# Output projection and wide layer in one stage, with the wide layer's weights cast ahead

**Trace summary.** One profiled execution on the slowest core, in us unless ns is written; L12 is line 12 of the kernel. 1 busy time (PEld: TensorE's weight loads), 2 busy tenths in 40 slices (PEclk: granted clock), 3 DMA queues, 4 the chain that ended last, 5 costly groups with the idle time before them and its releaser, 6 DMA issues. The chain is left out here.

```text
span 2916.9 us, 36056 instructions; the slowest of 8 cores (2901.2 to 2916.9 us)
## 1 busy us (share of the span) xinstructions
PE 2481.7 (85%) x11664; PEld 1117.5 (38%) x11664; DVE 1145.9 (39%) x1477; ACT 815.9 (28%) x1380; POOL 715.1 (25%) x519
## 2 busy tenths in 40 slices
PE   5999999989999999999556665479999597999994
PEld 2444344424444444443233333134444243444441
DVE  1002100058888888887545544011211221121132
ACT  0010000017777777777333333000000100000011
POOL 1232333350000000000242333243222133322233
PEclk9999999979999999999788788699999798999997
DMA  9866866641101000000443444995444889644487
GB/s 281 237 151 180 254 199 190 209 105 28 28 28 28 28 6 6 7 8 5 146 173 148 162 175 185 308 308 169 142 151 151 275 285 305 195 146 150 150 267 269
DMA packets 183380, 454.84 MB, mean 156 GB/s; under 512 B 11793, under 2 KB 20129, under 8 KB 170017
## 3 DMA queue, kind: packets, MB, share of 16 engines
q1 hardware_dynamic: 177010, 407.97, 44.2%
q10 hardware_dynamic: 6192, 44.57, 4.3%
HBM read 376.46 MB, written 67.63 MB: 152 GB/s over the span
## 5 line engine op out<-in xcount | busy, mean ns | idle before, releaser
L29 PE MATMUL pf<-wbf,x2T 128*128 128x512 bf16 x4096 | 940.5, 387 | 130.9 <-POOL wbf L882 126.8
L29 PEld LDWEIGHTS pf<-wbf,x2T 128*128 128x128 bf16 x4096 | 403.7, 99 | 647.0 <-issue 188.8
L460 DVE TENSOR_REDUCE racc<-sS 128x1 f32<-128x1024 f32 x512 | 611.7, 1222 | 69.7 <-PE sS L29 59.6
L504 ACT ACTIVATE probs<-rb 128x512 bf16<-128x512 f32 x1024 | 547.1, 599 | 165.1 <-PE rb L29 164.3
L882 POOL CAST wbf<-wst 128x1024 bf16<-128x1024 f32 x320 | 338.7, 1063 | 718.3 <-PE pf L29 483.3
L946 DVE TENSOR_TENSOR r<-pf,r 128x512 bf16<-128x512 f32 x128 | 86.0, 672 | 853.7 <-PE pf L29 850.2
L29 PE MATMUL pp<-OT,w_bf 128*128 128x512 bf16 x1536 | 361.5, 388 | 45.6 <-DVE w_bf L199 39.3
L29 PE MATMUL rb<-qe,kTa 128*128 128x512 bf16 x1024 | 320.4, 379 | 47.4 <-ACT probs L504 46.0
L29 PE MATMUL sS<-kTa,qm 128*128 128x512 bf16 x1024 | 312.2, 388 | 21.5 <-DVE racc L460 13.9
L29 PE MATMUL a<-probs,V 128*128 128x512 bf16 x1024 | 288.6, 379 | 0.2 <-ACT probs L504 0.2
L139 POOL CAST OT<-xstg 128x2048 bf16<-128x2048 f32 x96 | 181.7, 1893 | 411.4 <-PE pp L29 252.7
(11 more groups left out here) (67 smaller groups left out, 1079.0 us busy)
## 6 DMA issues: line engine op xcount, KB each, us to landing
wst<-wbT SPq DMA_DIRECT2D x320, 512.0 KB, 4.8
xstg<-xrot SPq DMA_DIRECT2D x96, 1024.0 KB, 7.3
xt<-xrow SPq DMA_DIRECT2D x16, 2048.0 KB, 11.7
out<-ost ACTq DMA_DIRECT2D x32, 1024.0 KB, 11.6
x2T_d<-x2t SPq DMA_DIRECT2D x16, 1024.0 KB, 3.9
x2r_d<-xr SPq DMA_DIRECT2D x16, 1024.0 KB, 6.8
x2T<-x2T_d SPq DMA_DIRECT2D x32, 512.0 KB, 10.3
V<-wkT SPq DMA_DIRECT2D x8, 1024.0 KB, 19.6
```

Of the source, the lines that this page charges most:

```text
L29: return pe.matmul(o, l, r, start=st, stop=sp, skip_group_check=True)
L460: dve.reduce_max(racc[:, (q % 2) * 8 + c:(q % 2) * 8 + c + 1], S[i % 2][:], AX.X, negate=True).then_inc(s_sr, 1)
L504: act.activation(probs[s % 7][:, k * WE:k * WE + WE], R[(s * WE2 + k) % NE][:], AF.Exp).then_inc(s_exp, 1)
```

**Starting point.**

- median of 3 runs (lowest to highest): 2940.74 us (2918.84 to 3056.15)
- the profiled execution's own time, and its span: 2918.52 us, 2916.9 us
- mean granted TensorE clock, all cores: 0.935 to 0.942
- busy: TensorE matmul, VectorE, ScalarE, GpSimd: 2481.7, 1145.9, 815.9, 715.1 us
- read from and written to HBM: 376.46 MB, 67.63 MB

**Task.**

```python
# attention (8 heads of 64), scores and softmax over 4096 keys
qk = (x @ Wqk_w.T + Wqk_b).reshape(b, n, H, E, 2)
v = (x @ Wv_w.T + Wv_b).reshape(b, n, H, E)
attn = jax.nn.softmax(einsum('bhqd,bhkd->bhqk', q, k)) / sqrt(512)
a = einsum('bhsl,bhlv->bhsv', attn, v) @ Wo_w.T + Wo_b
x = layernorm(x + a)                          # x: (4, 4096, 4096)
# wide layer 4096 x 4096, with a router and 8 low-rank experts, the top 2 used
combine = top2_normalised(softmax(x @ W_router.T))
h = einsum('nd,erd->ner', x, A_stack) * combine[..., None]
x = layernorm(x + x @ W_base.T + b_base + einsum('ner,eor->no', h, B_stack) * 2.0)
```

**Change tried.** The wide layer's weights are read, cast and written back as bfloat16 to memory during the attention stage, by a queue of loads that also brings the output projection's weights in halves of the former size. To make room, the attention keeps 6 buffers of probabilities instead of 7; its value matmuls lag less, and the sums and the division of a unit come one step earlier. The output bias is split into two bfloat16 rows in the first stage. The third and fourth stages become one block whose tiles share memory: the rows of x are loaded ahead of the stores, the transposed tiles lag by another half tile, a third buffer holds normalised tiles, three tiles of the wide layer's first step are computed between the last transposes, and the wide layer loads bfloat16 weights straight into its ring.

```diff
--- before.py
+++ after.py
-SUM_AT, DIV_AT = 2, 3
+SUM_AT, DIV_AT = 1, 2
...
+                dve.wait_ge(d_bo, 16)
+                dve.tensor_copy(bo2[0], bof).then_inc(s_bo, 1)
+                dve.wait_ge(s_bo, 1)
+                dve.tensor_tensor(bof, bof, bo2[0], ALU.subtract).then_inc(s_bo, 1)
+                dve.wait_ge(s_bo, 2)
+                dve.tensor_copy(bo2[1], bof).then_inc(s_bo, 1)
...
-        return max(2, (10 - kp + 1) // 2 if kp < 6 else 0)
+        return max(2, (9 - kp) // 2 if kp < 4 else 0)
...
-        wstgo = sb("wstgo0", [128, 1024], F32)
-        probs = [sb("probs%d" % i, [128, 1024], BF16) for i in range(7)]
+        wf = [sb("wf%d" % i, [128, 512], F32) for i in range(2)]
+        wb = [sb("wb%d" % i, [128, 1024], BF16) for i in range(2)]
+        probs = [sb("probs%d" % i, [128, 1024], BF16) for i in range(6)]
...
+                def load_wf(n):
+                    wait_pos(sp, s_wc, n - 1)
+                    if n < 32:
+                        src = K["woT"].ap()[(n // 8) * 128:(n // 8) * 128 + 128,
+                                            (n % 8) * 512:(n % 8) * 512 + 512]
+                    else:
+                        c, dc = (n - 32) // 32, n % 32
+                        src = K["wbT"].ap()[dc * 128:dc * 128 + 128, c * 512:c * 512 + 512]
+                    sp.dma_start(wf[n % 2][:], src).then_inc(d_wf.sem(n), 16)
+                def store_wb(m):
+                    sp.wait_ge(s_wc, 32 + 2 * m + 2)
+                    sp.dma_start(K["wbb_d"].ap()[m // 16, :, (m % 16) * 1024:(m % 16) * 1024 + 1024],
+                                 wb[m % 2][:]).then_inc(d_wb.sem(m), 16)
...
-                    if u < 16:
-                        hh, c = u // 4, u % 4
-                        wait_pos(sp, s_wo, u)
-                        sp.dma_start(wstgo[:], K["woT"].ap()[c * 128:(c + 1) * 128,
-                                                            hh * 1024:(hh + 1) * 1024]
-                                     ).then_inc(d_wo, 16)
+                    for n in range(9 * u, 9 * u + 9):
+                        load_wf(n)
+                        if n >= 35 and n % 2:
+                            store_wb((n - 35) // 2)
+                store_wb(127)
+                for m in (126, 127):
+                    d_wb.wait(sp, m)
...
-                for n in range(16):
-                    hh, c = n // 4, n % 4
-                    pool.wait_ge(d_wo, 16 * n + 16)
-                    pool.tensor_copy(wo_bf[:, c * D + hh * 1024:c * D + hh * 1024 + 1024],
-                                     wstgo[:]).then_inc(s_wo, 1)
+                for n in range(32):
+                    d_wf.wait(pool, n)
+                    pool.tensor_copy(wo_bf[:, n * 512:n * 512 + 512], wf[n % 2][:]).then_inc(s_wc, 1)
+                for n in range(32, 288):
+                    m = (n - 32) // 2
+                    d_wf.wait(pool, n)
+                    if n % 2 == 0:
+                        d_wb.wait(pool, m - 2)
+                    pool.tensor_copy(wb[m % 2][:, (n % 2) * 512:(n % 2) * 512 + 512], wf[n % 2][:]
+                                     ).then_inc(s_wc, 1)
...
-                            wait_pos(act, s_av, s - 6)
+                            wait_pos(act, s_av, s - 5)
...
-def stage_o(nc, K):
+def stage_of(nc, K):
...
+    load_at = {(1, 7): 2, (2, 2): 3, (8, 5): 4, (9, 3): 5, (10, 5): 6, (11, 5): 7}
+    NR = 8
...
+        pf = bank
+        x2T = ([wo_bf[:, i * D:i * D + D] for i in range(4)] + [xr[i][:] for i in range(2)]
+               + [x2t[i][:] for i in range(2)])
+        r2 = ([bBb[:, i * 2048:i * 2048 + 2048].bitcast(BF16) for i in range(2)]
+              + [bo2[:], ar_bf[:, 0:D]] + [xn[i][:] for i in range(3)] + [OT[:, 2 * T:4 * T]])
+        br_bf = OT[:, 0:2 * T]
+        wbf = [xt[1 + i // 4][:, (i % 4) * 1024:(i % 4) * 1024 + 1024].bitcast(BF16) for i in range(NR)]
...
+                def load_w(n):
+                    wait_pos(sp, s_wu, 4 * (n - NR) + 4)
+                    sp.dma_start(wbf[n % NR],
+                                 K["wbb_d"].ap()[(n // 8) % 8, :, (n % 8) * 2048:(n % 8) * 2048 + 2048]
+                                 ).then_inc(d_w.sem(n), 16)
...
-                sp.dma_start(bof, K["c_bo"].ap()).then_inc(d_c, 16)
-                load_x(0)
...
+                load_xo(0)
+                sp.wait_ge(s_z, 1)
+                sp.dma_start(bo2[0:2, :].rearrange("i (p n) -> i p n", n=128), K["bo_d"].ap()
+                             ).then_inc(d_bo, 16)
+                load_xo(1)
                 for n in range(4):
                     wait_pos(sp, s_arc, n - 1)
-                    sp.dma_start(chunks(arst[n % 2], 8), ar_r[:, 8 * n:8 * n + 8, :]
+                    sp.dma_start(arst[n % 2].rearrange("p (c n) -> p c n", c=8), ar_r[:, 8 * n:8 * n + 8, :]
                                  ).then_inc(d_ar.sem(n), 16)
-                sp.wait_ge(s_bo, 3)
-                sp.dma_start(bo2[1:2, :], bolo).then_inc(d_bo, 16)
-                load_x(1)
-                sp.wait_ge(d_bo, 16)
-                load_x(2)
+                load_xo(2)
                 sp.dma_start(bBb[:], K["c_bB"].ap()).then_inc(d_c, 16)
-                for t in range(NT):
-                    sp.wait_ge(s_te, 4 * t + 4)
-                    sp.dma_start(x2T_d.ap()[t, :, :], x2t[t % 2][:]).then_inc(d_xt.sem(t), 16)
-                    sp.wait_ge(s_xr, 4 * t + 4)
-                    sp.dma_start(x2r_d.ap()[t, :, :], xr[t % 2][:]).then_inc(d_xr.sem(t), 16)
-                    load_x(t + 3)
-                sp.wait_ge(s_he, NT)
-                sp.dma_start(K["hs_d"].ap(), hsT[:]).then_inc(d_hs, 16)
+                for i in range(NT + 2):
+                    load_xo(i + 3)
+                    if i == 4:
+                        for h in range(2):
+                            sp.dma_start(ost[2 + h], K["ballT"].ap()[:, h * 2048:h * 2048 + 2048]
+                                         ).then_inc(d_br.sem(h), 16)
+                    if i in (14, 15):
+                        sp.wait_ge(s_xn, i)
+                        for n in range(4 * (i - 14), 4 * (i - 14) + 4):
+                            load_w(n)
+                    if i == 15:
+                        sp.wait_ge(s_po, 8 * NT)
+                        for f in range(2):
+                            for t in range(3):
+                                load_x(t, f)
+                    if i == 17:
+                        for f in range(2):
+                            load_x(3, f)
+                        load_r(2)
+                        sp.wait_ge(s_xr, 4 * NT)
+                        load_r(0)
+                        load_r(1)
+                    if i >= 2:
+                        t = i - 2
+                        sp.wait_ge(s_xr, 4 * t + 4)
+                        sp.dma_start(x2r_d.ap()[t, :, :], xr[t % 2][:]).then_inc(d_xr.sem(t), 16)
+                        sp.wait_ge(s_te, 4 * t + 4)
+                        sp.dma_start(x2T_d.ap()[t, :, :], x2t[t % 2][:]).then_inc(d_xt.sem(t), 16)
+                sp.wait_ge(s_ar, NT)
+                load_r(3)
                 for t in (NT - 2, NT - 1):
                     d_xr.wait(sp, t)
                     d_xt.wait(sp, t)
-                sp.wait_ge(d_hs, 16)
+                for n in range(8, NP):
+                    load_w(n)
+                    if (n // 8, n % 8) in load_at:
+                        p = load_at[n // 8, n % 8]
+                        if p >= 4:
+                            sp.wait_ge(s_wu, 32 * (FIRST[p - 4] + 8))
+                        for f in range(2):
+                            for t in (2 * p, 2 * p + 1):
+                                load_x(t, f)
+                        if p < 4:
+                            for t in (2 * p, 2 * p + 1):
+                                load_r(t)
...
+                def ahead(t, n):
+                    if n == 0:
+                        pe.wait_ge(s_r, 8 * NT)
+                        pe.wait_ge(d_x[2 * t], 16)
+                    for dc in range(4 * n, 4 * n + 4):
+                        slab(0, t, dc)
...
+                    if t == active[s][0] and dc % 4 == 0:
+                        d_w.wait(pe, n // 4)
...
+                for t in range(NT + 5):
+                    if t >= 5:
+                        turn_hs(t - 5)
                     for c in range(8):
                         if t < NT:
                             piece(t, c)
-                        if 2 <= t < NT + 2 and c % 2:
-                            turn(t - 2, c // 2)
-                            if c > 1:
-                                ranks(t - 2, c // 2 - 1)
-                    if 2 <= t < NT + 2:
-                        ranks(t - 2, 3)
+                        k = 4 * t + c // 2 - 9
+                        if c % 2 and 0 <= k < 4 * NT:
+                            turn(k // 4, k % 4)
+                        if c % 2 and 0 <= k - 1 < 4 * NT:
+                            ranks((k - 1) // 4, (k - 1) % 4)
```

(195 more changed lines are left out.)

291 lines of the change are left out of this document (54 added, 237 removed).

**After the run.** Change in run time: -9.9%.

The changed kernel takes 2638.01 us (median of 4 runs) against 2932.11 us for the kernel before in the same session: a ratio of 0.9009, 95% interval 0.8951 to 0.9067; this ratio, and every ratio and range of kernel times below, is from executions in which no die was disturbed. The profiled execution took 2636.59 us, its slowest core 2635.0 us.

What follows compares the result with a forecast made beforehand. The prediction took TensorE's waits for memory as what the change acts on: 2918.5 - 107 (output projection) - 25 (its start) - 121 (wide layer) - 15 (seam) = 2650, with a little for the unforeseen 2660 us; range 2600 to 2770.

Steps and rivals of the forecast that it cites:

- Output projection: Output projection: with loads first, VectorE's 145.7 us wait for rows of x goes; TensorE's work sets some 18 us a tile, -107 us.
- Start of the output projection: Start of the output projection: the bias store holding the first piece for 22.1 us goes, with some loading around it, -25 us.
- Wide layer and seam: Wide layer and its start: -121 us for weights, -20 us for step 0 between the last transposes, +5 us for their tail.
- fewer bytes and no cast: Wide layer, 1082 us: half the bytes and no cast leave 911 us, plus 20 at the end and 30 around steps 8 to 10.
- the first step put between the last transposes: Seam into the wide layer: three tiles of step 0 computed between the last transposes save 20 us.
- the longer tail: Seam: the last transposes, with tiles of step 0 between them, have a longer tail that gives back 5 us.
- The step that failed: Seam: the claim that three tiles of step 0 between the last transposes save 20 us.
- Attention: Attention stage: held unchanged, since its limits are VectorE and TensorE.
- The strongest case against it: Attention: if 288 loads and casts took turns on two buffers, they need 1526 us against some 790; kernel ends near 3390 us.
- a reserve of 10 us: Whole kernel: a little added for the unforeseen, taking the sum of 2650 us to the forecast of 2660 us.

**Why the prediction was right.**

The forecast was 2660 us with a range of 2600 to 2770; 2638.01 us lies in it. The gain has two main causes of about equal size. One is the order of one queue: with nothing changed but that queue (the loads of x moved ahead of the two stores of a tile, and these two swapped), the output projection went from 362.8 to 268.4 us between its first and last add, 94.4 us. The other is the wide layer's weights in bfloat16: alone, with a ring as long as that of the changed kernel, they shortened the stretch from the last add to the last matmul from 1112.0 to 1021.4 us, 90.6 us, and reading the same weights twice took 62.1 us back of 88.7 us in a run with a slightly shorter ring.

- Output projection, forecast -107 us: the wait for rows of x goes, and TensorE's own work sets 18 us a tile instead of some 25. Measured -114.1 us, 15.5 us a tile instead of 22.7. The mechanism was right; that the size fits is in part luck, since both levels lay 2 to 2.5 us a tile too high. The 212 us of pieces and 92 us of transposes and ranks that were added up as TensorE's work give 19 us a tile and not 18, and they are busy times of groups that overlap: between the first and the last add TensorE was busy for 235 to 239 us before and 206 to 214 us in the changed kernel. They were also counted at the clock of before; the granted clock in this stretch went from 0.83 to 0.85 (over the cores) to 0.91 to 0.94 as TensorE's gaps closed, and stood at 0.91 to 0.93 with the loads of x moved alone.
- Start of the output projection, forecast -25 us: measured -12.1 us. This term was sized too large. It took the whole 22.1 us wait for the bias and added to it, but 7.3 us of wait for the bias row remain, and the first rows of x have to land in any case.
- Wide layer and seam, forecast -121 us for fewer bytes and no cast, -20 us for the first step put between the last transposes, +5 us for the longer tail, -136 us in all: measured -142.4 us. The sum was right and its parts were not. The bfloat16 weights made 90.6 us. Between two stages with these weights and one block with no load started early lie 36.2 us, for which the forecast had no term; 8.4 us of them arise ahead of the wide layer's first matmul. Of the rest, one wait for weights is seen in the trace, 11.77 us on one core with two stages against 3.8 us in the single block, where the next tiles are loaded seven pieces later; how the rest divides is open. Starting the loads early made 8.4 us more, and the step between the transposes 7.2 us instead of 20. The four add up to 142.4 us. The step that failed is the one that credited work between the last transposes with its own length: such work wins only the waits that it fills, and those fell by 9.6 us (copies and gate, medians over the cores), while the wait for weights grew by 2.7 us.
- Attention, forecast unchanged: measured -12.4 us. That the added 288 loads and casts cost nothing was right (756.5 us with them and nothing else changed there, 755.9 before). The forecast left out that the shorter lags could gain. The earlier sums alone did not (758.0 us); what did is not shown.
- The strongest case against it was loads and casts taking turns at 4.8 us and 0.5 us each. A load of half the size landed in 3.3 us and a cast took 616 ns, but the 288 loads were issued within 742 us, 2.6 us each: loads overlapped loads. The last cast ended at 1373.8 us on core 0, some 6 us before the last sum of the attention.

So the two main mechanisms held, but that the total came within 1% is luck. Three terms were too large by 56.1 us together (90.6 instead of 121, 12.1 instead of 25, 7.2 instead of 20). Against them stood 57.0 us without any term (36.2 for the single block, 8.4 for early loads, 12.4 in the attention), 7.1 us more in the output projection, a reserve of 10 us and 5 us held back for the longer tail of the transposes.

**What to carry to other kernels.**

Where a row says that an engine waits for a load, look first at what stands ahead of the load in its queue: a store that waits for the end of a pipeline holds every load behind it, and moving these loads was worth a third of this whole change. The same holds for loads among each other: 4 MB that are needed later stood ahead of a piece of weights that was needed at once. Weights that are read several times can be cast once in a stage whose DMA is idle; here that cost the stage nothing and gave the one that follows 90.6 us, part of it by the bytes. Work put into gaps at a seam is worth the waits that it removes, less the new ones for its own inputs, not its own length; run the merged stage without it before crediting it. And compare two kernels that differ in one block or two only when their loads stand in the same places.

**What the runs showed that was not expected.**

A tiny VectorE instruction got much longer beside GpSimd. The scaling of the gate (128x8, float32, in and out of on-chip memory) has a minimum of 231 ns and in the changed kernel a maximum of 2077 ns; its 16 instances took 15.5 us in all, against 5.0 us before and 18.2 us when only the rows of x were moved. Timeline of the changed kernel, VectorE and then GpSimd, core 0:

```profile
1449.10 0.23 DVE L899 TENSOR_SCALAR small<-small 128x8 f32<-128x8 f32 x1
...
1465.98 2.08 DVE L899 TENSOR_SCALAR small<-small 128x8 f32<-128x8 f32 x1
```

```profile
1449.22 8.43 POOL L744 TENSOR_TENSOR xr<-xn,bBb 128x1024 bf16<-128x1024 bf16 x4 [8.23 <-DMA x2r_d<-xr]
1465.89 8.43 POOL L744 TENSOR_TENSOR xr<-xn,bBb 128x1024 bf16<-128x1024 bf16 x4 [8.23 <-DMA x2r_d<-xr]
```

Started 0.12 us before GpSimd's additions it takes 0.23 us; started 0.09 us after them it ends at 1468.06 us, when the first of the four (2.14 us each) ends. The adds with an operand in PSUM stayed at 676 ns. The Trainium skill, "SBUF — State Buffer", section SBUF: two separate sides, says that VectorE and GpSimd share one pair of ports under an exclusive lock held for the whole instruction; the trace agrees for this instruction.
